# A transformer layer: the first head's half keys and queries copied from SBUF to SBUF, GpSimd normalising every second group of rows

**Profiler page.** The page is one execution under the profiler, slowest core; times in us unless marked ns, Lnnn a source line. Parts: engine busy times, 40 slices in busy tenths (PEclk is TensorE's granted clock), DMA queues, the critical chain, the costliest instruction groups (busy, mean ns, idle before and its releaser), DMA issues.

```text
span 1145.3 us, 29821 instructions
## 1 busy us (share of the span) xinstructions
PE 1095.7 (96%) x11290; PEld 785.9 (69%) x11290; DVE 1017.9 (89%) x2277; ACT 915.6 (80%) x1261; POOL 524.5 (46%) x552
## 2 busy tenths in 40 slices
PE   4869999999999999999999999999999999799898
PEld 2527777777777777777777777777777776587655
DVE  5779999999999999999999999999999998976575
ACT  5478888888888888888888888888888889665462
POOL 3645555555555555555555555555555554700000
PEclk9979999999999999999999999999999999899999
DMA  6341111233220000000000000000000000000001
GB/s 190 105 121 35 27 34 34 37 38 39 51 73 27 3 2 2 2 2 16 2 2 2 3 2 3 1 3 2 3 1 3 2 3 2 4 1 1 1 20 56
DMA packets 24131, 27.21 MB, mean 24 GB/s; under 512 B 6644, under 2 KB 21236, under 8 KB 23668
## 3 DMA queue, kind: packets, MB, share of 16 engines
q1 hardware_dynamic: 23988, 25.31, 9.2%
HBM read 18.28 MB, written 6.82 MB: 22 GB/s over the span
## 4 chain that ended last, share of the span: by engine, by line
PE 85%; DVE 6%; ACT 5%; issue 3%; DMA 1%; POOL 1%; SPq 0%; DVEq 0%; ACTq 0%; POOLq 0%
PE PS L1118 39%; PE PS L1109 19%; PE PS L1095 10%; PE PS L1085 9%; PE PS L1289 3%; PE PS L1248 2%; PE PS L1302 1%; DVE PR L857 1%; PE PS L1237 1%; ACT PF L488 1%; ACT PF L575 1%; ACT PF L640 1%; DVE AB L769 1%; PE PS L1058 0%; DVE QC L981 0%
## 5 line engine op out<-in xcount | busy, mean ns | idle before, releaser
L447 POOL TENSOR_TENSOR PR<-PF 128x448 f16<-128x448 f32 x496 | 462.8, 933 | 434.9 <-DVE PR L857 434.9
L1118 PE MATMUL PS<-VP,PF 128*128 128x129 f16 x4096 | 561.6, 221 | 1.3 <-DVE PR L857 1.2
L1118 PE MATMUL PS<-VP,PR 128*128 128x129 f16 x4096 | 558.8, 220 | 0.0
L575 ACT ACTIVATE PF<-PS 128x1024 f32<-128x1024 f32 x512 | 523.2, 1022 | 8.7 <-PE PS L1109 8.7
L857 DVE TENSOR_TENSOR PR<-PF 128x576 f16<-128x576 f32 (+1 forms) x512 | 456.4, 892 | 44.9 <-ACT PF L575 44.0
L1118 PEld LDWEIGHTS PS<-VP,PR 128*128 128x128 f16 x4096 | 400.5, 98 | 104.7 <-issue 0.5
L1118 PEld LDWEIGHTS PS<-VP,PF 128*128 128x128 bf16 x4096 | 401.0, 98 | 57.6 <-DVE PR L857 2.9
L551 ACT ACTIVATE AB<-PS 128x512 f32<-128x512 f32 x512 | 306.2, 598 | 99.6 <-DVE MX L769 73.1
L769 DVE CUSTOM_DVE_ANT_0 AB<-PS,AB 128x512 f32<-128x512 f32 x512 | 347.9, 680 | 13.1 <-PE PS L1095 5.3
L1109 PE MATMUL PS<-QC,KA 99*128 99x512 bf16 x1024 | 306.4, 380 | 6.0 <-ACT PF L575 3.9
L1085 PE MATMUL PS<-KB,QC 96*128 96x512 bf16 x256 | 99.3, 388 | 8.8 <-DMA KB<-uv_parts 3.7
(11 more groups left out here) (124 smaller groups left out, 718.3 us busy)
## 6 DMA issues: line engine op xcount, KB each, us to landing
QC<-MPT SPq DMA_DIRECT2D x252, 0.8 KB
q_parts<-PT SPq DMA_DIRECT2D x8, 384.0 KB, 3.4
QC<-q_parts SPq DMA_DIRECT2D x24, 128.0 KB, 4.7
XS<-x_dram SPq DMA_DIRECT2D x4, 512.0 KB, 6.2
out_dram<-XS SPq DMA_DIRECT2D x16, 128.0 KB, 1.7
QC<-q_parts SPq DMA_DIRECT2D x48, 32.0 KB, 1.9
QC<-q_parts SPq DMA_DIRECT2D x24, 64.0 KB, 2.8
KA<-k_parts SPq DMA_DIRECT2D x6, 192.0 KB, 4.0
```

Of the source, the lines that this page charges most:

```text
L447: nc.gpsimd.tensor_tensor(PR[:, s % 4, 0:width], PF[:, s % 4, 0:width], PHI[:, s % 4, 0:width], ALU.subtract).then_inc(r_pool, 1)
L575: nc.scalar.activation(PF[:, s % 4, :].rearrange("p (k n) -> p k n", k=2), SCO[:, 2 * (s % 2):2 * (s % 2) + 2, :], ACT.Exp).then_inc(e_don ...
L1118: last = nc.tensor.matmul(ACC[:, i, :], p[:, s % 4, col:col + P], VP[:, 2 * s + k, kv_of(b), 0:ACCW], start=(s == 0 and k == 0 and i % 2 = ...
```

**Old kernel.**

| what | us |
|---|---|
| median of 3 runs (lowest, highest) | 1149.69 (1148.86, 1149.7) |
| the profiled execution's own time | 1147.13 |
| its span | 1145.3 |
| TensorE matmul busy | 1095.7 (96%) |
| VectorE busy | 1017.9 (89%) |
| ScalarE busy | 915.6 (80%) |
| GpSimd busy | 524.5 (46%) |

**Task.**

```python
h = layernorm(x)                                  # 2048 x 256, eps 1e-5
q, k, v = split(h @ W_attn)                       # widths 256, 64, 256
q, k = rope(q), rope(k)
scores = einsum('bkgql,...', q, k) / 16 ** 0.5    # 16 heads, 2048 x 2048 each
x = x + softmax(scores) @ v @ W_out + b_out
g = layernorm(x)
x = x + (sigmoid(g @ Q(w1).T) * (g @ Q(w2).T)) @ Q(w3).T   # Q(w) = clip(round(w / mean|w|), -1, 1)
```

**Change tried.** The (query part, key part) pairs are put in another order, so that the pairs of one query part lie together and their key parts are 0, 1, 2 or 0, 1 or 0. Keys then come with one transfer for each such group (three for six), and single pairs occupy every third, or second, partition. Block 0's queries and the first half keys no longer go by DRAM: 6 and 12 transfers copy them from PT straight to their places, as soon as the parts exist. Head 0's queries of the first 512 aren't loaded from DRAM again; head 1's come after those of the other groups. GpSimd normalises row groups 1 and 3, ScalarE groups 0 and 2. The small exponential ahead of the long loop stands after the last `turned` in place of after `mid(10)`.

```diff
-TERMS = [(0, 0), (0, 1), (1, 0), (1, 1), (0, 2), (2, 0)]
+TERMS = [(0, 0), (0, 1), (0, 2), (1, 0), (1, 1), (2, 0)]
+KGROUPS = ((0, 3), (3, 2), (5, 1))
...
-    k_parts = nc.dram_tensor("k_parts", (3, NKV * DK, L), bf16, kind="Internal").ap()
+    k_parts = nc.dram_tensor("k_parts", (NKV * DK, 3, L), bf16, kind="Internal").ap()
...
+            def own_half_keys(w, group):
+                first, n = KGROUPS[group]
+                if n == 3:
+                    sp.wait_ge(low_p, UVI + w + 1)
+                else:
+                    sp.wait_ge(mid_a, UVI + w + 1)
+                for z in range(2):
+                    sp.dma_start(KB[DK * first:DK * (first + n), 2 * w + z, :],
+                                 PT[64 * z:64 * z + DK, (UVI + w) % PSLOTS, 0:n, :]).then_inc(kb_own, 16)
+            def own_queries(half, part):
+                i = NC + half
+                if part < 2:
+                    sp.wait_ge(mid_a, i + 1)
+                else:
+                    sp.wait_ge(low_p, i + 1)
+                first, n = KGROUPS[part]
+                at = DK * first + half * HF * n
+                sp.dma_start(QC[at:at + HF * n, 0, :],
+                             PT[0:HF, i % PSLOTS, part:part + 1, :].to_broadcast([HF, n, 512])).then_inc(q_own, 16)
...
-            for g in range(len(TERMS)):
-                keys_in(g, slice(0, 1), k_in)
-            for i in range(NC, NC + 4):
-                send(i)
+            keys_in(0, k_in)
+            own_queries(0, 0)
+            own_queries(0, 1)
+            send(4)
+            own_queries(0, 2)
+            own_queries(1, 0)
+            own_queries(1, 1)
+            send(5)
+            own_queries(1, 2)
+            for group in (2, 1, 0):
+                own_half_keys(0, group)
+            send(6)
+            for group in (2, 1, 0):
+                own_half_keys(1, group)
+            send(7)
...
-            first_queries(0)
-            sp.wait_ge(*sent(UVI))
-            sp.wait_ge(*sent(UVI + 1))
-            half_keys(0)
             for i in range(8, 12):
                 send(i)
             first_queries(1)
...
             first_queries(3)
+            first_queries(0)
...
+            def normalise_rows(j):
+                pool.wait_ge(rs_ready, j // 2 + 1)
+                for n in range(4 * j, 4 * j + 4):
+                    nc.gpsimd.tensor_scalar(XN[:, n, :], XS[:, n, :], MV[:, n, 0:1], RS[:, 5, n:n + 1],
+                                            ALU.subtract, ALU.mult).then_inc(xn_p, 1)
+            normalise_rows(1)
+            normalise_rows(3)
...
             square_root(slice(0, 8), std_a)
             normalise_rows(0)
-            normalise_rows(1)
             turned(0)
             square_root(slice(8, 16), std_a)
+            normalise_rows(2)
             turned(1)
-            normalise_rows(2)
-            normalise_rows(3)
             hi(0)
...
             turned(3)
+            nc.scalar.activation(WS[:, 15:16], SC[:, 5:6], ACT.Exp, scale=0.0)
...
             mid(10)
-            nc.scalar.activation(WS[:, 15:16], SC[:, 5:6], ACT.Exp, scale=0.0)
...
-            pe.wait_ge(kb_in[0], 16 * len(TERMS))
-            pe.wait_ge(q_in[0], 16 * len(TERMS))
+            pe.wait_ge(kb_own, 16 * 12)
+            pe.wait_ge(q_own, 16 * 6)
```

More of the change, by code:

```diff
@@ L142, in layer @@
         dch = sem("dch")
-        (std_a, rs_ready, xn_ready, tr_ready, xnt_a, rw_zero) = map(sem, (
-            "std_a", "rs_ready", "xn_ready", "tr_ready", "xnt_a", "rw_zero"))
+        (std_a, rs_ready, xn_a, xn_p, tr_ready, xnt_a, rw_zero) = map(sem, (
+            "std_a", "rs_ready", "xn_a", "xn_p", "tr_ready", "xnt_a", "rw_zero"))
         (k_ready, q_ready, v_ready, roped, hi_a, rem_p, mid_a, low_p) = map(sem, (
@@ L148, in layer @@
         q_in = [sem(f"q_in{j}") for j in range(NC)]
-        (q_h2, q_h4, q_h8, k_rest) = map(sem, ("q_h2", "q_h4", "q_h8", "k_rest"))
+        (q_own, kb_own, q_h2, q_h4, q_h8, k_rest) = map(sem, (
+            "q_own", "kb_own", "q_h2", "q_h4", "q_h8", "k_rest"))
         (k_in, k_ones, amax_d, aall_p, vscale, v_hi, vp_ready) = map(sem, (
@@ L276, in send @@
                 elif half is None:
-                    sp.dma_start(k_parts[:, :, j * 512:(j + 1) * 512].rearrange("q r n -> r q n"),
-                                 PT[0:64, i % PSLOTS, :, :]).then_inc(parts_out[i % PSLOTS], 16)
+                    sp.dma_start(k_parts[:, :, j * 512:(j + 1) * 512], PT[0:64, i % PSLOTS, :, :]).then_inc(parts_out[i % PSLOTS], 16)
                 else:
@@ L284, in rows_of, with keys_in @@
             def rows_of(g):
[L285 to L290, removed]
+                first, n = KGROUPS[0] if g < 3 else KGROUPS[1] if g < 5 else KGROUPS[2]
+                return slice(DK * first + g - first, DK * (first + n), n)
+            def keys_in(kv, done):
+                for first, n in KGROUPS:
+                    sp.dma_start(KA[DK * first:DK * (first + n), kv * L:(kv + 1) * L],
+                                 k_parts[DK * kv:DK * (kv + 1), 0:n, :]).then_inc(done, 16)
             def half_keys(kv):
@@ L320, in first_queries @@
                 for g in range(len(TERMS)):
-                    queries_in(g, 0, 2, j, j + 1, q_in[j])
-            first_queries(0)
-            sp.wait_ge(*sent(UVI))
-            sp.wait_ge(*sent(UVI + 1))
-            half_keys(0)
+                    queries_in(g, 0 if j else 1, 2, j, j + 1, q_in[j])
             for i in range(8, 12):
@@ L334, in _ @@
             first_queries(3)
+            first_queries(0)
+            sp.wait_ge(*sent(UVI))
+            sp.wait_ge(*sent(UVI + 1))
             sp.wait_ge(v_ready, 2 * NC)
@@ L345, in later_loads @@
                     queries_in(n - 3, 4, 8, 0, NC, q_h4)
-                    keys_in(n - 3, slice(1, NKV), k_rest)
+                    if n - 2 < NKV:
+                        keys_in(n - 2, k_rest)
                 elif n < 15:
@@ L465, in hi @@
                     act.wait_ge(*sent(i - PSLOTS))
+                if i == NC + PSLOTS:
+                    act.wait_ge(q_own, 16 * 6)
+                if i == UVI + PSLOTS:
+                    act.wait_ge(kb_own, 16 * 12)
                 nc.scalar.copy(PT[0:rows, i % PSLOTS, 0, :], whole(i)).then_inc(hi_a, 1)
@@ L488, in normalise_rows @@
                     nc.scalar.activation(XN[:, n, :], XS[:, n, :], ACT.Identity, bias=RS[:, 6, n:n + 1],
-                                         scale=RS[:, 5, n:n + 1]).then_inc(xn_ready, 1)
+                                         scale=RS[:, 5, n:n + 1]).then_inc(xn_a, 1)
             def turned(j):
@@ L1041, in _ @@
                     n = 4 * j + i
-                    pe.wait_ge(xn_ready, n + 1)
+                    pe.wait_ge(xn_p if j % 2 else xn_a, 4 * (j // 2) + i + 1)
                     for c in range(DC):
@@ L1202, in _ @@
             max_transposes(0)
-            pe.wait_ge(k_in, 16 * len(TERMS))
+            pe.wait_ge(k_in, 16 * len(KGROUPS))
             pe.wait_ge(k_ones, 1)
@@ L1219, in _ @@
             for b in range(1, NB):
+                if b == NC - 2:
+                    pe.wait_ge(q_in[0], 16 * len(TERMS))
                 if b == 2 * NC - 2:
@@ L1223, in _ @@
                     pe.wait_ge(q_h4, 16 * len(TERMS) * NC)
-                    pe.wait_ge(k_rest, 16 * len(TERMS))
+                    pe.wait_ge(k_rest, 16 * len(KGROUPS) * (NKV - 1))
                 if b == 8 * NC - 2:
@@ L1228, in _ @@
                     kv = (b + 2) // 16
-                    pe.wait_ge(kb_in[kv % 2], 16 * len(TERMS) * (kv // 2 + 1))
+                    pe.wait_ge(kb_in[kv % 2], 16 * len(TERMS) * ((kv + 1) // 2))
                 pe_block(b)
```

**Estimate beforehand.** Only the first 80 us or so change; the long loop behind keeps TensorE full and hands the start's gain on unshrunk. 1.3 + 1.4 = 2.7 us off 1149.7 gives 1147.0 us, range 1144.7 to 1149.3.

**After the run.** Run time stayed within half a per cent, down by 0.18%.

The changed kernel took 1146.65 us (median of 20 runs, 1144.77 to 1147.68), the kernel before 1148.8 us (median of 20 runs, 1146.05 to 1149.79). The ratio is 0.9982, with a 95% interval of 0.9975 to 0.9989: about 2.1 us (1.3 to 2.9) faster. The one execution that was profiled took 1147.51 us with a span of 1145.7, and its span alone would show no gain over the 1145.3 of before: single executions of one kernel differ by over 3 us. So the medians say how much, and the traces, stage by stage, say where.

What follows compares the result with a forecast made beforehand.

Steps and rivals of the forecast that it cites:

- the two terms of the sum: Start of the kernel: 1.3 us from splitting the normalising plus 1.4 us from moving the table load, 2.7 us together.
- First step, normalising: Start: with four tiles on ScalarE, last key matmuls and first queries come about 1.3 us earlier.
- A detail of that step: Start, GpSimd's normalising: a tile of 256 columns should take under 0.6 us, four done before TensorE asks.
- Second step, direct copies: Ahead of the bounds: first bound tile near 55 us instead of 60.60, off the path, bringing about nothing.
- Third step, the table load: Ahead of the first absolute value: load and small exponential move into a rotation wait near 30 us, gaining 1.4 us.
- The way to the other side: Sends and bounds: small copies, low clock and slowed VectorE could cost 5 us, ending at 1152; chance of slower 0.06.
- The clock part: Bounds: TensorE, idle longer ahead of the second bound tile, runs longer at the low clock, 0.61 us a tile.
- The third part of it: Start: normalising on GpSimd slows VectorE, counted within the possible 5 us cost.

**Why the prediction held, and which of its terms were mis-sized.**

Forecast were 1147.0 us and a gain of 2.7; measured were 1146.65 us and a gain of 2.1 (ratio 0.9982, 0.9975 to 0.9989). The sign and the place are right; of the two terms of the sum one was too small (1.3 us where the traces show 2.0) and the other, 1.4 us, brought nothing that the runs can tell from zero. That the sum came out near is luck in so far as these two errors offset each other, and the time came out nearer still, within 0.4 us, because the forecast started from 1149.7, the median of three runs, where that of twenty is 1148.8.

Terms of this part: the last key matmuls are those of the fourth row group (start 30.55 us before, 29.17 in the changed kernel); the bound tiles are the first matmuls of queries with half keys, some 32 us later; the first absolute value is ScalarE's first step on them; and the transposes of the maxima end the first block's bounds, some 45 us after those key matmuls.

**The main cause is that GpSimd normalises half of the row groups.** With that alone changed in the kernel before, the time fell from 1148.31 to 1146.54 us (ratio 0.9984, 0.9975 to 0.9993). With everything else of the change kept and the normalising put back on ScalarE, it was 1148.39 us against 1148.55 (0.9996, 0.9987 to 1.0004). Ahead of the loop the work of the start runs as one chain through the turned groups, the keys and the rotations, and ScalarE's normalising stood in it: with the normalising alone changed the last key matmuls started at 28.91 us in place of 30.55, and the second bound tile followed 32.32 us later, exactly as before. The loop behind keeps TensorE busy 100.00 of 100 us (100 to 200 us), so it hands on what reaches it.

**First step, normalising: right in kind, too small.** It was put at 1.3 us up to the last group's key matmuls. In the five traces in which GpSimd helps, these matmuls start at 28.55 to 29.17 us (mean 28.80); in the two in which ScalarE does it all in its old order, at 30.55 and 31.14 (mean 30.85). The difference is 2.0 us. Two halves make it up. The copy of group 1 comes at 19.34 on average in place of 20.30, as ScalarE no longer does group 1 ahead of the first copy. And from that copy to the last key matmuls it takes 9.46 us in place of 10.55, because groups 2 and 3 are no longer both normalised ahead of the copy of group 2. The forecast took the first half in full and then let TensorE's own work swallow most of the second. It had the wrong batch for the first half: it reckoned from ScalarE's second, but before that copy ScalarE sat idle for 4.56 us in the kernel before, waiting for TensorE to turn group 1. What moved was the copy of group 0 behind the first batch, from 14.29 to 13.19 us, and the matmuls behind it; that the size came out at 1.0 us either way is luck. A kernel in which ScalarE alone normalises, but each group just ahead of its need, had the first half and not the second (19.47, then 10.46 us), and its time was 1147.8 us, ratio 0.9995 (0.9986 to 1.0004), 1.3 us above the 1146.54 with GpSimd's help beside the same kernel before. So the second engine pays, and the order alone doesn't.

**A detail of that step, wrong without harm.** A tile on GpSimd was put at under 0.6 us, from a subtraction of 512 columns in 1.15. It took 1.2 to 1.35. The groups were ready all the same: group 1 at 15.33 for transposes at 17.95, and group 3 at 22.62 for transposes at 26.97.

**Second step, direct copies: off the path, as forecast.** They were said to bring the first bound tile to about 55 us and nothing else. It came at 58.96, because the queue issued the twelve small copies of half keys from 49 to 57 us, 0.62 to 0.66 us each. In the pairs of kernels that differ in the copies and not in the load, the tile came 29.79 us after the last key matmuls with them and 30.84 without, 29.03 and 30.04: they are worth 1.0 us at the tile, not 5. It did not matter. In a kernel with the same normalising and table load but without the copies, the first absolute value came 33.22 us after the last key matmuls, with the copies 33.24, and the time was 1145.85 us (0.9978, 0.9969 to 0.9987). What the second bound tile waits for is the last rotation on VectorE.

**Third step, the table load: forecast 1.4 us, worth nothing that the runs can tell from zero.** This is the term that failed. With the load put back in its old place the kernel took 1146.29 us (0.9979, 0.9971 to 0.9988), no slower than the changed one at 0.9982. (In the kernels without the direct copies the early load had 0.9978 and the late one 0.9984, with intervals that overlap.) The load does leave its place: it took 1.28 us at 63.16 directly ahead of the first absolute value, and in the changed kernel that value starts 0.18 us behind the second tile. (The Trainium skill, "ScalarE: Activation LUTs", section "What ACT_TABLE_LOAD costs", gives about 1283 ns for the load, and the trace agrees with 1.28 us. It adds some 1380 ns of draining for a switch of sets; here the activation behind the load began 0.01 to 0.02 us after its end, and the load 0.01 us after the instruction ahead of it, so these traces show none.) Two things ate the gain.

- Near 30 us the load was said to fall into a wait. That wait, for the rotation of the third keys, was 0.28 us long; the load and the small exponential take 1.4. They held back ScalarE's cast of the third keys to bf16, GpSimd's subtractions for their low parts slid onto VectorE's half sum (the first sum or difference of keys), and that took 1.53 us in place of 0.68. From the last key matmuls to the second bound tile it takes 33.03 to 33.06 us in all traces with the early load and 32.32 to 32.34 in all with the late one: 0.7 us lost. (The Trainium skill, "GPSIMD Engine Reference", section "8. Key points", says that GpSimd shares its SBUF interfaces with VectorE and contends with VectorE instructions with two SBUF inputs; the half sum is one, and the trace agrees.)
- The remaining 0.8 us (33.24 against 34.02 us to the first absolute value) was gone by the transposes of the maxima: 45.36 us after the last key matmuls, against 44.74 before. In the two kernels with GpSimd's help and the late load it was 45.51 and 45.54, so the loss meets whatever comes early, the normalising's gain too; of the load's 1.4 us, 0.15 and 0.45 us are left here (45.36 against 45.51, 45.09 against 45.54). The eight value matmuls between the bound tiles run on TensorE's clock, and it was low there. In the kernel before they took:

```profile
68.04 0.61 PE L1085 MATMUL PS<-KB,QC 96*128 96x512 bf16 x1
...
68.44 2.68 PE L1031 MATMUL PS<-PR,XNT 128*128 128x256 f32 x8
...
70.96 0.38 PE L1095 MATMUL PS<-KB,QC 96*128 96x512 bf16 x1
```

and in the changed kernel:

```profile
66.12 0.61 PE L1135 MATMUL PS<-KB,QC 96*128 96x512 bf16 x1
...
66.53 3.62 PE L1081 MATMUL PS<-PR,XNT 128*128 128x256 f32 x8
...
69.94 0.63 PE L1145 MATMUL PS<-KB,QC 96*128 96x512 bf16 x1
```

A bound tile at 0.38 us is the full clock of 2.4 GHz, one at 0.61 or 0.63 the lower of 1.2 GHz. The granted clock was 0.50 up to 70 us in both kernels, and in the microsecond behind it 0.99 before and 0.73 in the changed one. So the value matmuls that reach TensorE 1.9 us sooner run longer at half speed: 3.62 us in place of 2.68. By the granted clock of each microsecond, in all eight traces it came back between 68.8 and 71.2 us, though it had fallen anywhere between 59.1 and 65.4. With TensorE given idle matmuls to do around the first bound tile, the clock held to 65 us, the stretch to the transposes shrank from 45.36 to 44.69 us, and the kernel took 1145.01 us (0.9971, 0.9959 to 0.9982; six runs).

**The way to the other side** was that small copies delay the later sends and that the bounds run longer at the low clock, together up to 5 us. The sends were not late (58.02 us against 58.81). The clock part happened, at a fraction of that price: the way from the last key matmuls to the transposes grew by 0.6 us (45.36 against 44.74). The third part of it, that normalising on GpSimd slows VectorE, was small: the second scales came at 17.13 us in place of 16.96, and with the normalising alone changed the way to the second bound tile stayed at 32.32 us.

What stays open: where all of the gain lies. The median fell by 2.1 us, but the transposes of the maxima came only 0.8 us sooner in the changed kernel's trace (74.53 against 75.29). Over the traces they came at 74.24 us on average in the four kernels in which GpSimd helps and TensorE has no idle matmuls, and at 75.55 in the two with ScalarE in its old order: 1.3 us. The profiled execution of the kernel before was itself a quick one, 1147.13 us against a median of 1148.8, and from the transposes to the end of the span single executions took 1070.0 to 1071.2 us. Open too is how much the clock takes from the median. Its falls move by some microseconds from trace to trace, each kernel has one trace, and the differences left over (0.3 to 0.7 us) are below what the intervals of the times resolve. Two kernels with ScalarE normalising and no idle matmuls need 44.67 and 44.66 us up to the transposes, no more than the one with idle matmuls. A second fall of the clock, between 82 and 89 us in all eight traces, was not varied. That TensorE's idle time causes the fall ahead of the bounds was tried only in so far as filling it put the fall off by some 5 us.

**What to carry to other kernels.**

In a start where one engine hands to the next, look for the engine that does a whole batch ahead of a short copy that others wait for. Moving half of the batch to an idle engine paid 2 us here although that engine needs more than twice as long per tile (1.2 to 1.35 us against 0.52), because its tiles were ready 2.6 and 4.3 us before they were asked for. A fixed cost moved into a wait only pays if the wait is longer than the cost, and what it delays must not land on another engine's busy stretch. A transfer shortened is worth nothing while another input of the same instruction comes later.

**What the runs showed of the hardware that was not expected.**

- GpSimd's `tensor_scalar` with both scalars taken per partition needed 1.2 to 1.35 us for 256 columns of fp32, while its `tensor_tensor` took 1.15 us for 512. Its time for one tensor input can't be read off from that for two. (The Trainium skill, "GPSIMD Engine Reference", section "4.1 Engine selection", calls elementwise add, multiply or max with one input roughly line-rate on GpSimd; this form, a subtraction and a multiplication by per-partition scalars, took 4.7 to 5.3 ns a column against 2.2 for the two-input subtraction, so the trace doesn't bear that out for it.)
- TensorE's first work runs at half pace although the clock column says 1.00. The four key matmuls of group 0 took 3.56 to 3.75 us, those of group 1 1.98. When the pace doubles differs between executions: the eight transposes behind took 1.04 to 1.72 us, and the copy of group 1 behind them shifted by up to 0.6 us between kernels with the same order ahead of it (19.11 to 19.71, 20.00 and 20.59), and all that follows with it. (The Trainium skill, "TensorE: Matmul & The Clock Gate", section "What's actually happening", says that the throttled state is the default and activity releases it; the durations agree, the clock column of this stretch doesn't show it.)
